# The last chunk's probability sums shared between VectorE and GpSimd, and the first chunk's maxima counted out anew

## Chip, cores and metric

One core of a Trainium2 chip runs the whole program. The metric is device time in microseconds, as the median of several executions. The profile comes from one more execution, with the hardware profiler.

## What is computed

The reference is one pre-norm block: x plus attention plus a mixture of experts, both on the layer-normed x. S = 2048 tokens, D = 128, 16 heads of 64, T5-like relative position bias, no causal mask, and 14 experts of which each token takes one. All in float32.

```python
q = heads(hidden_states @ Wq); k = heads(hidden_states @ Wk); v = heads(hidden_states @ Wv)
scores = jnp.einsum('bhqd,bhkd->bhqk', q, k)
scores = scores + bias                      # rel_emb[bucket(key - query)]
attn = jax.nn.softmax(scores.astype(jnp.float32), axis=-1)
out = jnp.einsum('bhqk,bhkd->bhqd', attn, v)
out = out @ Wo
...
logits = x @ router_w; assignments = jnp.argmax(logits, axis=-1)
hid = gelu(x @ w1[e] + b1[e], approximate=False); all_out = hid @ w2[e] + b2[e]
moe_out = selected expert's output * its softmax weight
...
x = x + attention(xn) + moe(xn)
```

## The kernel before

**Tiling.** The 16 heads are taken as PAIRS = 8 pairs. A pair goes through CH = 4 chunks of 512 queries, a chunk through 16 units u, one tile of 128 keys each (UNITS = 64 a pair), in BLOCKS = 8 blocks of BLOCK = 2 units. For a unit TensorE forms the scores of both heads in one of two PSUM buffers `sc` (eight matmuls, line 705); VectorE adds the position bias where queries and keys are near (line 1263); ScalarE takes the exponential into one of RING = 8 buffers `probs` (line 1031, or lines 1028 and 1029 with one bias per head); TensorE multiplies the probabilities of the block before with the values into `ob` (line 711).

**The sums.** The softmax denominators need the sum of a chunk's probabilities over its 16 key tiles. GpSimd adds the tiles up in `p_sum[c % 2]`, 128x1024: at u = 1 tiles 0 and 1 (line 611), from u = 2 on one tile to what is there (line 614), fifteen additions a chunk. Semaphore `p_summed` counts them, by two at the first. ScalarE, ahead of an exponential that reuses a ring buffer, waits until `probs_used` (the values) and `p_summed` say that it is free. Once the sum is whole, `denominators` on TensorE (line 720) takes 32 matmuls with a column of ones, VectorE the reciprocal `rden`, TensorE spreads it over the rows (line 728), VectorE multiplies it with the stored output (`normalise`, line 1269), TensorE projects (line 737), and VectorE adds the result to `y` (line 1274). In every chunk but the last these are tasks of the next chunk's blocks 3, 4 and 6, between its matmuls. For the last chunk they stand at the end of the program, one behind another, and the transfer of `y` to `out` follows.

**VectorE in the last chunk.** It has no maxima left there. It adds the biases in blocks 0 to 2, the chunk before's reciprocal (block 3), normalise (block 4) and projected rows (block 6), and in blocks 4 to 7 four additions of the weighted expert outputs `xn` (records name the tile `xs`) to `y`, 128x512 in SBUF (line 1346).

**The first maxima.** Row maxima of the scores are formed in advance, a chunk ahead: 16 tasks a chunk, each two matmuls into the one PSUM buffer `mb` (line 688) and on VectorE either one reduction (line 1215) or, where the bias is near, two fused additions with maximum (line 1220). TensorE forms the next only when VectorE is through with the last (`mb_done`). Chunk 0 of pair 0 forms all 16 of chunk 1, FIRST_MAXES[b] of them in block b: the first ahead of the block's scores, the last behind them, and a middle one, where there are three, between the two units. In the same chunk VectorE chooses the experts (block 0, `choose`) and works out the tokens' places (block 4, `places`, lines 1135 to 1154), both behind the maxima of their block in its order. TensorE's other tasks in `pb` there are KEY (block 1), QRY (2), PREFIX (3) and KEY (5).

**What sets the order.** Each engine's program is written out by hand as a fixed sequence. Transfers go through SP's queue, but for the scatter and the gather of tokens, which stand in GpSimd's queue between its additions.

Of the kernel before, what the change touches and what calls it, by code (L numbers as in the profile page):

```python
# [11 lines left out]
P = 128  # L12
# [104 lines left out]
MAXES = len(MAX_ORDER[0])  # L117
EARLY = 2

FIRST_MAXES = (2, 1, 3, 3, 2, 3, 2)  # L120


def max_tasks(first, last):
# [77 lines left out]
def group_at(kind, m):  # L201

    return next(pb_at(i, (kind, m)) for i in range(PAIRS) if (kind, m) in PB_TASKS[i].values())

# [39 lines left out]
def build(nc, x, wq, wk, wv, wo, rel_emb, router_w, w1, b1, w2, b2, consts, out):  # L246
    ctx = ExitStack()
    with ctx:
# [112 lines left out]
        exp_done = sem("exp_done")  # L361
        probs_used = sem("probs_used")
        p_summed = sem("p_summed")
        o_stored = sem("o_stored")
        mb_ready = sem("mb_ready")
        mb_done = sem("mb_done")
# [191 lines left out]
        @block.gpsimd  # L558
        def _(pool):
            filled = [0]  # L560

            def fill(ap, value):
                if filled[0]:
                    pool.wait_ge(fixed_set, filled[0])
                pool.memset(ap, value).then_inc(fixed_set, 1)
                filled[0] += 1

            fill(epst[:, :], EPS)
            fill(ones[:, :], 1.0)
            fill(hot[:, 0:PADS, :], 0.0)  # L570
            for p in range(2):
                fill(seen[p][:, 0:PADS, :], 0.0)
                fill(ntiles[p][:, 0:PADS], 0.0)
            fill(mcol[:, :, :], 0.0)
            fill(one_row[:, :].bitcast(F32), 0.0)
            for h in range(2):
                fill(one_row[h * HALF:h * HALF + 1, :].bitcast(F32), 1.0)
            fill(zeros[:, :], 0.0)
            pool.memset(pool_mark[:, 0:1], 0.0).then_inc(p_summed, RING)


            pool.wait_ge(hot_done, 1)
            for d in range(4):
                a, b, w = hot if d == 0 else seen[1 - d % 2], seen[d % 2], 1 << d
                if d:
                    pool.wait_ge(seen_done, d)
                pool.tensor_tensor(b[:, PADS:, :], a[:, PADS:, :], a[:, PADS - w:PADS + T - w, :],
                                   ALU.add).then_inc(seen_done, 1)

            def bases():  # L590

                pool.wait_ge(ntiles_done, 1)
                for d in range(4):
                    a, b, w = ntiles[d % 2], ntiles[(d + 1) % 2], 1 << d
                    if d:
                        pool.wait_ge(ntiles_done, d + 1)
                    pool.tensor_tensor(b[:, PADS:], a[:, PADS:], a[:, PADS - w:PADS + E - w], ALU.add).then_inc(ntiles_done, 1)
                pool.wait_ge(ntiles_done, 5)
                pool.tensor_scalar(base[:, :], ntiles[0][:, PADS - 1:PADS + E - 1], float(P), -1.0,
                                   ALU.mult, ALU.add).then_inc(base_done, 1)  # L600

            def sum_probs(i, c, u):

                if u == 0:
                    return
                n = UNITS * i + T * c + u
                r = T * c + u
                s = p_sum[c % 2]
                pool.wait_ge(exp_done, n + 1)
                if u == 1:  # L610
                    pool.tensor_tensor(s[:, :, :], ring(r - 1)[:, :, :], ring(r)[:, :, :], ALU.add).then_inc(p_summed, 2)  # L611
                    return
                pool.wait_ge(p_summed, RING + n)
                pool.tensor_tensor(s[:, :, :], s[:, :, :], ring(r)[:, :, :], ALU.add).then_inc(p_summed, 1)  # L614

            def scatter(t):

                if t == 0:
                    pool.wait_ge(zeros_out, 16)
                    pool.wait_ge(slots_done, 1)  # L620
                pool.indirect_dma_start(xs_dram, bass.IndirectOffsetOnAxis(ap=slot_u[:, t:t + 1], axis=0),
                                        xn[:, t, :], None).then_inc(scattered, 16)

            def gather(t):

                if t == 0:
                    pool.wait_ge(ys_out, 16 * XG)
                pool.indirect_dma_start(xn[:, t, :], None, ys_dram,  # L628
                                        bass.IndirectOffsetOnAxis(ap=slot_u[:, t:t + 1], axis=0)).then_inc(gathered[t // TC], 16)

            for i in range(PAIRS):
                for c in range(CH):
                    for u in range(T):
                        sum_probs(i, c, u)
                        if (i, c, u) == (0,) + BASES_AFTER:
                            bases()
                        unit = UNITS * i + T * c + u

                        t, rest = divmod(unit - T, SCATTER_STEP)
                        if not rest and 0 <= t < T:  # L640
                            scatter(t)
                        t, rest = divmod(unit - GATHER_FROM, GATHER_STEP)
                        if not rest and 0 <= t < T:
                            gather(t)
# [7 lines left out]
        def _(pe):  # L652
# [59 lines left out]
                                   start=(u == 0), stop=(u == T - 1), tile_position=(0, h * HALF))  # L712
                mm.then_inc(probs_used, 1)

            def denominators(c):
                for h in range(2):
                    for t in range(TC):
                        for half in range(2):
                            at = t * P + half * HALF
                            mm = pe.matmul(pb[rows(half), h * TC + t:h * TC + t + 1], p_sum[c % 2][:, h, at:at + HALF],  # L720
                                           ones[:, 0:1], start=True, stop=True, tile_position=(0, half * HALF))
                return mm

            def spread():
# [114 lines left out]
            def pb_task(i, par, first, last, c, b, slot):  # L839
# [7 lines left out]
                if kind == KEY:  # L847
                    if m == 0:

                        pe.wait_ge(w_in[1 - par], 24 * (i + (3 if par else 2)))  # L850
                    mm = project_in(pb, KEY, m, 1 - par)
                elif kind == QRY:
                    further, chunk = pair_of(m)
                    mm = project_in(pb, QRY, chunk, par if not further else 1 - par)
                elif kind == VAL:
                    mm = values_in(pb, m, wqkv[:, 1 - par, VAL, :])
                elif kind == DEN:

                    pe.wait_ge(p_summed, RING + UNITS * i + T * c)
                    mm = denominators(m % CH)  # L860
                elif kind == SPREAD:
                    mm = spread()
                elif kind == PREFIX:
                    pe.wait_ge(seen_done, 4)
                    mm = counts()
                elif kind == PROJ:
                    if m == 0:
                        pe.wait_ge(wo_in[par], 8 * (i + (1 if par else 2)))
                    mm = project_out(wo_sb[:, 1 - par if m < 0 else par, :])
                elif kind == MROW:  # L870
                    pe.wait_ge(mcol_done, CH * i + m + 1)
                    mm = maxima_row()
                elif kind == SORTED:
                    if m == 0:
                        pe.wait_ge(xs_in, 16)
                    mm = turned_tokens(m)
                elif kind == HID:
                    pe.wait_ge(w1_in, 32 * tiles_of(m // 2)[-1] + 32)
                    mm = hidden(m)
                else:  # L880
                    pe.wait_ge(w2_in, 32 * tiles_of(m)[-1] + 32)
                    pe.wait_ge(h_done, m + 1)
                    mm = outputs(m)
# [54 lines left out]
            for k in range(BLOCK):  # L938
                values(1, CH - 1, T - BLOCK + k)
            pe.wait_ge(pb_done, pb_before(PAIRS))  # L940
            pe.wait_ge(p_summed, RING + UNITS * PAIRS)
            denominators(CH - 1).then_inc(pb_ready, 1)
            pe.wait_ge(pb_done, pb_before(PAIRS) + 1)
            spread().then_inc(pb_ready, 1)
            pe.wait_ge(pb_done, pb_before(PAIRS) + 2)
# [3 lines left out]
        def _(act):  # L949
# [65 lines left out]
            def exponential(i, first, c, u):  # L1015
# [6 lines left out]
                    act.wait_ge(scores_ready, n + 1)  # L1022
                if not (first and c == 0 and u < RING):
                    act.wait_ge(probs_used, n + 1 - RING)
                    act.wait_ge(p_summed, n + 1)
                p, s = ring(T * c + u), sc[u % 2]
                if right_based(c, key_tile(u)):
                    act.activation(p[:, 0, :], s[:, 0, :], ACT.Exp, bias=near_right[0])  # L1028
# [68 lines left out]
        def _(dve):  # L1097
# [156 lines left out]
            def near(i, c, u):  # L1254
# [5 lines left out]
                if (c, u) == NEAR_UNITS[0]:  # L1260
# [2 lines left out]
                dve.tensor_tensor(s[:, :, a:b], s[:, :, a:b], e_near[:, :, version, col:col + b - a],  # L1263
                                  ALU.add).then_inc(near_added, 1)

            def normalise(stored):

                dve.wait_ge(o_stored, stored)
                return dve.tensor_tensor(o_norm[:, :], pb[:, :], o_raw[:, :], ALU.mult)
# [6 lines left out]
            def pair(i, par, first, last):  # L1276
# [15 lines left out]
                for c in range(CH):  # L1292
                    for b in range(BLOCKS):
# [6 lines left out]
                        for k in range(2):  # L1300
# [32 lines left out]
                            elif kind == OUT:  # L1333
# [2 lines left out]
                                dve.tensor_tensor(xs[:, TC * m:TC * m + n, :],  # L1336
                                                  pb[:, 0:n * P].rearrange("p (j d) -> p j d", d=D),
                                                  b2_t[:, 0:n, :], ALU.add).then_inc(pb_done, 1)
                        if last and c == CH - 1 and b >= BLOCKS - CH:

                            q = b - (BLOCKS - CH)
# [79 lines left out]
```

## Time and profile before

| what | value |
|---|---|
| median of 3 runs | 1407.17 us (1407.02 to 1408.65) |
| profiled execution: its own time | 1408.34 us |
| profiled execution: span | 1406.5 us, mean granted clock 0.992 |
| TensorE matmul busy | 1367.0 us (97%) |
| GpSimd busy | 1181.6 us (84%) |
| VectorE busy | 887.0 us (63%) |
| ScalarE busy | 703.1 us (50%) |

The span runs from the first to the last instruction of the profiled execution; 1.84 us of that execution's own time lie outside it. Busy shares are averages over the whole span. A granted clock of 1.00 is TensorE's 2.4 GHz, 0.50 its 1.2 GHz.

### The profile page before, as it was taken

How to read it: one execution, taken by the hardware profiler on the slowest of the kernel's cores; microseconds unless marked ns; L12 is line 12 of the kernel's file. 1: busy time of each engine (PE TensorE's matmuls, PEld its weight loads, DVE VectorE, ACT ScalarE, POOL GpSimd, SP SyncE). 2: the span in 40 equal slices, each digit the busy share in tenths (PEclk: the TensorE clock that was granted, in tenths of full speed). 3: DMA queues.
4: the chain of work that ended last, by engine and by line, in shares of the span. 5: the costliest groups of instructions: out<-in, count | busy, mean ns of one | idle time of the engine just before them, and what ended most of it. 6: DMA issues, size and time to landing. Idle time of an engine off the chain costs nothing.

```text
span 1406.5 us, 26836 instructions
## 1 busy us (share of the span) xinstructions
PE 1367.0 (97%) x10675; PEld 772.6 (55%) x10675; DVE 887.0 (63%) x1870; ACT 703.1 (50%) x1077; POOL 1181.6 (84%) x538
## 2 busy tenths in 40 slices
PE   6899999999999999999999999999999999999995
PEld 2445555555555555555555556555655555555553
DVE  7676665666567666666666666666665666667632
ACT  2455445544455545544455544465455554455461
POOL 0489999998988888889877887778788999999996
PEclk9999999999999999999999999999999999999997
DMA  6000100001000031001001122111120001000001
GB/s 173 0 3 14 44 31 5 9 1 34 24 3 7 1 119 31 3 7 34 23 15 40 27 70 68 31 39 31 35 70 3 7 7 38 27 5 7 5 1 30
DMA packets 50733, 39.61 MB, mean 28 GB/s; under 512 B 12112, under 2 KB 46928, under 8 KB 50608
## 3 DMA queue, kind: packets, MB, share of 16 engines
q1 hardware_dynamic: 49584, 35.80, 8.9%
q0 software_dynamic: 1024, 2.10, 0.5%
q8 instruction: 84, 1.38, 0.4%
q14 instruction: 41, 0.34, 0.1%
HBM read 31.84 MB, written 6.05 MB: 27 GB/s over the span
## 4 chain that ended last, share of the span: by engine, by line
PE 79%; POOL 13%; DVE 3%; issue 2%; ACT 2%; POOLq 0%; DMA 0%; SPq 0%; DVEq 0%; ACTq 0%
PE sc L705 27%; PE ob L711 26%; POOL p_sum L614 11%; PE mb L688 10%; PE pb L672 4%; PE pb L720 2%; PE pb L737 2%; PE pb L681 2%; PE pb L728 2%; DVE mx L1215 1%; PE pb L696 1%; PE pb L824 1%; PE pb L834 1%; POOL p_sum L611 1%; POOL xs L628 1%
## 5 line engine op out<-in xcount | busy, mean ns | idle before, releaser
L614 POOL TENSOR_TENSOR p_sum<-p_sum,probs 128x1024 f32<-128x1024 f32 x448 | 1067.8, 2384 | 134.4 <-ACT probs L1029 59.0
L1215 DVE TENSOR_REDUCE mx<-mb 128x2 f32<-128x1024 f32 x331 | 404.7, 1223 | 209.6 <-PE mb L688 209.4
L711 PE MATMUL ob<-probs,v_sb 128*64 128x512 f32 x2048 | 487.7, 597 | 0.0
L1031 ACT ACTIVATE probs<-sc 128x1024 f32<-128x1024 f32 x256 | 248.6, 1023 | 330.5 <-PE sc L705 183.0
L1028 ACT ACTIVATE probs<-sc,e_near 128x512 f32<-128x512 f32 x256 | 176.3, 689 | 296.6 <-PE sc L705 175.9
L1220 DVE CUSTOM_DVE_ANT_0 mb<-mb,max_tables_sb 128x512 f32<-128x512 f32 x346 | 232.8, 710 | 111.9 <-issue 111.7
L711 PEld LDWEIGHTS ob<-probs,v_sb 128*64 128x64 f32 x2048 | 134.8, 137 | 199.7 <-issue 190.1
L688 PE MATMUL mb<-k_hi,q_hi 64*128 64x512 f32 x1008 | 229.6, 450 | 10.2 <-DVE mx L1215 5.4
L688 PEld LDWEIGHTS mb<-k_hi,q_hi 64*128 64x128 f32 x1008 | 94.6, 184 | 215.6 <-issue 117.8
L705 PE MATMUL sc<-q_hi,k_hi 64*128 64x512 f32 x1024 | 203.2, 393 | 0.0
L705 PE MATMUL sc<-q_lo,k_hi 64*128 64x512 f32 x1024 | 202.5, 391 | 0.0
L705 PE MATMUL sc<-m_row,one_row 64*128 64x512 f32 x1024 | 202.0, 389 | 0.0
L705 PE MATMUL sc<-q_hi,k_lo 64*128 64x512 f32 x1024 | 202.0, 390 | 0.0
L1029 ACT ACTIVATE probs<-sc,e_near 128x512 f32<-128x512 f32 x256 | 175.9, 687 | 0.0
L1263 DVE TENSOR_TENSOR sc<-sc,e_near 128x436 f32<-128x436 f32 (+2 forms) x176 | 108.7, 638 | 26.7 <-PE sc L705 24.6
L705 PEld LDWEIGHTS sc<-q_hi,k_lo 64*128 64x128 f32 x1024 | 96.9, 185 | 21.8
L705 PEld LDWEIGHTS sc<-m_row,one_row 64*128 64x128 f32 x1024 | 96.7, 185 | 22.0
L705 PEld LDWEIGHTS sc<-q_lo,k_hi 64*128 64x128 f32 x1024 | 96.8, 185 | 21.6
L705 PEld LDWEIGHTS sc<-q_hi,k_hi 64*128 64x128 f32 x1024 | 96.9, 186 | 18.6 <-issue 3.2
L611 POOL TENSOR_TENSOR p_sum<-probs 128x1024 f32<-128x1024 f32 x32 | 76.4, 2388 | 23.0 <-ACT probs L1029 22.9
L672 PE MATMUL pb<-wide,wqkv 128*64 128x512 f32 x240 | 66.5, 633 | 0.0
L1220 DVE DVE_READ_ACCUMULATOR2_ANT mx<- 128x1 f32 x352 | 49.3, 140 | 0.0
(117 smaller groups left out, 777.2 us busy)
## 6 DMA issues: line engine op xcount, KB each, us to landing
max_tables_sb<-bias_by_distance SPq DMA_DIRECT2D x16, 576.0 KB, 4.2
w_sb<-in_L_ffn_w SPq DMA_DIRECT2D x58, 128.0 KB, 2.2
e_near<-bias_by_distance SPq DMA_DIRECT2D x16, 384.0 KB, 4.2
sorted_tokens<-zeros SPq DMA_DIRECT2D x1, 1856.0 KB, 11.4
b_t<-in_L_ffn_b SPq DMA_DIRECT2D x29, 64.0 KB, 3.0
sorted_outputs<-xs SPq DMA_DIRECT2D x7, 256.0 KB, 3.6
y<-in_L_attn_hidden_states SPq DMA_DIRECT2D x4, 256.0 KB, 3.3
out<-y SPq DMA_DIRECT2D x4, 256.0 KB, 2.2
```

The costliest lines, as they stand in the source:

```text
L611: pool.tensor_tensor(s[:, :, :], ring(r - 1)[:, :, :], ring(r)[:, :, :], ALU.add).then_inc(p_summed, 2)
L614: pool.tensor_tensor(s[:, :, :], s[:, :, :], ring(r)[:, :, :], ALU.add).then_inc(p_summed, 1)
L672: mm = pe.matmul(bank[rows(h), :], wqkv[:, wpar, kind, rows(h)], tokens[:, c * QB:(c + 1) * QB], start=True, stop=True, tile_position=(0, ...
L688: mm = pe.matmul(bank[:, h, :], q_hi[rows(h), t * P:(t + 1) * P], k_hi[kpar][rows(h), (CH - 1 - b) * QB:(CH - b) * QB], start=True, stop=T ...
L705: mm = pe.matmul(sc[u % 2][:, h, :], k[rows(h), :], q[rows(h), :], start=(n == 0), stop=(n == len(terms) - 1), tile_position=(h * HALF, 0))
L711: mm = pe.matmul(ob[rows(h), :], v_sb[vpar][:, u, rows(h)], ring(T * c + u)[:, h, :], start=(u == 0), stop=(u == T - 1), tile_position=(0, ...
L1028: act.activation(p[:, 0, :], s[:, 0, :], ACT.Exp, bias=near_right[0])
L1029: act.activation(p[:, 1, :], s[:, 1, :], ACT.Exp, bias=near_right[1]).then_inc(exp_done, 1)
L1031: act.activation(p[:, :, :], s[:, :, :], ACT.Exp).then_inc(exp_done, 1)
L1215: dve.tensor_reduce(mx[c % 2][:, :, at, b], bank[:, :, :], AX.X, ALU.max).then_inc(mb_done, 1)
L1220: r = dve.tensor_tensor_reduce(bank[:, h, :], bank[:, h, :], e_max[h][:, col:col + QB], 1.0, LOW, ALU.add, ALU.max, accum_out=mx[c % 2][:, ...
L1263: dve.tensor_tensor(s[:, :, a:b], s[:, :, a:b], e_near[:, :, version, col:col + b - a], ALU.add).then_inc(near_added, 1)
```

## The change

In the last chunk of the last pair GpSimd adds up only the even units (2 with 0, then 4 to 14), into `p_sum[1]`. VectorE adds up the odd ones (3 with 1, then 5 to 15) into `p_sum[0]`, which is free once the chunk before has its denominators. ODD_SUMS says in which block VectorE adds which units; they stand behind the block's tasks and ahead of its addition to `y`. A new semaphore `odd_summed` counts them, and ScalarE's wait for a ring buffer asks the count of the engine that reads it. The last denominators accumulate both tiles in PSUM, so they are 64 matmuls instead of 32. Beside that FIRST_MAXES becomes (2, 2, 2, 3, 1, 3, 3).

```diff
-FIRST_MAXES = (2, 1, 3, 3, 2, 3, 2)
+FIRST_MAXES = (2, 2, 2, 3, 1, 3, 3)
...
+ODD_SUMS = {3: (3,), 4: (5, 7), 5: (9, 11), 6: (13,), 7: (15,)}
+LAST_CHUNK = CH * PAIRS - 1
+
+
+def sums_for(n):
+
+    chunk, u = divmod(n, T)
+    if chunk < LAST_CHUNK:
+        return n + 1, 0
+    return (T * chunk + u // 2 + 1, 0) if u % 2 == 0 else (0, u // 2 + 1)
...
+        odd_summed = sem("odd_summed")
...
@@ sum_probs, GpSimd
                 s = p_sum[c % 2]
+                if CH * i + c == LAST_CHUNK:
+                    if u % 2:
+                        return
+                    pool.wait_ge(exp_done, n + 1)
+                    if u == 2:
+                        pool.tensor_tensor(s[:, :, :], ring(r - 2)[:, :, :], ring(r)[:, :, :], ALU.add).then_inc(p_summed, 2)
+                        return
+                    pool.wait_ge(p_summed, RING + T * LAST_CHUNK + u // 2)
+                    pool.tensor_tensor(s[:, :, :], s[:, :, :], ring(r)[:, :, :], ALU.add).then_inc(p_summed, 1)
+                    return
...
@@ denominators, TensorE
-            def denominators(c):
+            def denominators(sums):
                 for h in range(2):
                     for t in range(TC):
-                        for half in range(2):
...
+                        for n, part in enumerate(sums):
+                            for half in range(2):
+                                at = t * P + half * HALF
+                                mm = pe.matmul(pb[rows(half), h * TC + t:h * TC + t + 1], part[:, h, at:at + HALF],
+                                               ones[:, 0:1], start=(n == 0), stop=(n == len(sums) - 1),
+                                               tile_position=(0, half * HALF))
...
-                    mm = denominators(m % CH)
+                    mm = denominators([p_sum[m % 2]])
...
@@ end of TensorE's program
-            pe.wait_ge(p_summed, RING + UNITS * PAIRS)
-            denominators(CH - 1).then_inc(pb_ready, 1)
+            pe.wait_ge(p_summed, RING + UNITS * PAIRS - T // 2)
+            pe.wait_ge(odd_summed, T // 2)
+            denominators(p_sum).then_inc(pb_ready, 1)
...
@@ exponential, ScalarE
-                    act.wait_ge(p_summed, n + 1)
+                    even, odd = sums_for(n - RING)
+                    if even:
+                        act.wait_ge(p_summed, RING + even)
+                    if odd:
+                        act.wait_ge(odd_summed, odd)
...
@@ VectorE
+            def sum_odd(i, c, u):
+
+                n = UNITS * i + T * c + u
+                s = p_sum[(c + 1) % 2]
+                dve.wait_ge(exp_done, n + 1)
+                if u == 3:
+                    dve.tensor_tensor(s[:, :, :], ring(T * c + 1)[:, :, :], ring(T * c + 3)[:, :, :],
+                                      ALU.add).then_inc(odd_summed, 2)
+                    return
+                dve.wait_ge(odd_summed, u // 2)
+                dve.tensor_tensor(s[:, :, :], s[:, :, :], ring(T * c + u)[:, :, :], ALU.add).then_inc(odd_summed, 1)
...
+                        if last and c == CH - 1 and b in ODD_SUMS:
+                            for u in ODD_SUMS[b]:
+                                sum_odd(i, c, u)
                         if last and c == CH - 1 and b >= BLOCKS - CH:
```

## Rows read from the trace of the kernel before

**Rows 1.** The page's chain that ended last: shares of the span

```profile
PE 79%; POOL 13%; DVE 3%; issue 2%; ACT 2%; POOLq 0%; DMA 0%; SPq 0%; DVEq 0%; ACTq 0%
```

**Rows 2.** Chain in order of time, its end: start us, us, what

```profile
1391.27 2.35 POOL p_sum L614
...
1396.23 1.89 PE pb L720 x32
...
1398.40 2.00 PE pb L728 x16
...
1401.17 2.00 PE pb L737 x16
```

**Rows 3.** Timeline of TensorE and GpSimd, end: start us, us, engine, line, operation

```profile
1381.47 3.65 PE L711 MATMUL ob<-probs,v_sb 128*64 128x512 f32 x16
...
1360.04 36.05 POOL L614 TENSOR_TENSOR p_sum<-p_sum,probs 128x1024 f32<-128x1024 f32 x14
```

**Rows 4.** Busy by stretch: length, PE, PEld, DVE, ACT, POOL, clock, DMA, GB/s

```profile
79.00:79.50 0.50, 0.50 (x6) 0.04 (x2) 0.50 (x1) 0.00 (x0) 0.50 (x1) 0.74 0.00 0
82.00:83.00 1.00, 1.00 (x6) 0.30 (x4) 0.00 (x0) 0.51 (x2) 1.00 (x1) 0.68 0.00 0
1389.00:1390.00 1.00, 0.00 (x0) 0.00 (x0) 0.00 (x0) 0.00 (x0) 1.00 (x1) 0.98 0.00 0
1390.00:1391.00 1.00, 0.00 (x0) 0.00 (x0) 0.00 (x0) 0.00 (x0) 1.00 (x1) 0.50 0.00 0
```

**Rows 5.** Chain in order of time, denominators and spread in mid-kernel

```profile
111.29 1.03 PE pb L720 x32
...
116.60 1.02 PE pb L728 x16
```

**Rows 6.** Timeline of TensorE, first chunk

```profile
78.05 0.50 PE L688 MATMUL mb<-k_hi,q_hi 64*128 64x512 f32 x2 [2.06 <-DVE mx L1215]
...
82.36 2.03 PE L711 MATMUL ob<-probs,v_sb 128*64 128x512 f32 x8
...
88.86 0.50 PE L688 MATMUL mb<-k_hi,q_hi 64*128 64x512 f32 x2
```

**Rows 7.** Timeline of VectorE, first chunk

```profile
52.68 0.69 DVE L1220 CUSTOM_DVE_ANT_0 mb<-mb,max_tables_sb 128x512 f32<-128x512 f32 x1
...
70.73 1.23 DVE L1215 TENSOR_REDUCE mx<-mb 128x2 f32<-128x1024 f32 x1 [1.35 <-PE mb L688]
...
73.94 0.39 DVE L1135 TENSOR_TENSOR pb<-pb,base 128x224 f32<-128x224 f32 x1
...
76.78 1.22 DVE L1215 TENSOR_REDUCE mx<-mb 128x2 f32<-128x1024 f32 x1
...
86.00 1.58 DVE L1263 TENSOR_TENSOR sc<-sc,e_near 128x436 f32<-128x436 f32 x2
```

**Rows 8.** Timeline of VectorE from 1372 to 1374

```profile
1370.45 2.88 DVE L1346 TENSOR_TENSOR y<-xs,y 128x512 f32<-128x512 f32 x1
```

**Rows 9.** Chain in order of time, GpSimd's additions in the last chunk

```profile
1370.12 2.67 POOL p_sum L614
...
1372.92 2.65 POOL p_sum L614
```

**Rows 10.** Timeline of ScalarE, exponentials of units 8 to 15

```profile
1367.15 1.94 ACT L1031 ACTIVATE probs<-sc 128x1024 f32<-128x1024 f32 x2 [1.74 <-PE sc L705]
1371.94 1.94 ACT L1031 ACTIVATE probs<-sc 128x1024 f32<-128x1024 f32 x2 [2.84 <-PE sc L705]
1375.87 1.96 ACT L1031 ACTIVATE probs<-sc 128x1024 f32<-128x1024 f32 x2 [1.98 <-PE sc L705]
1380.65 1.95 ACT L1031 ACTIVATE probs<-sc 128x1024 f32<-128x1024 f32 x2 [2.83 <-PE sc L705]
```

**Rows 11.** Timeline of VectorE, last chunk

```profile
1364.26 0.21 DVE L1311 RECIPROCAL rden<-pb 128x8 f32<-128x8 f32 x1 [5.52 <-PE pb L720]
1369.10 0.69 DVE L1269 TENSOR_TENSOR o_norm<-pb,o_raw 128x512 f32<-128x512 f32 x1 [4.64 <-PE pb L728]
```

More of the change, by code:

```diff
@@ L713, in values @@
                 mm.then_inc(probs_used, 1)
-            def denominators(c):
+            def denominators(sums):
                 for h in range(2):
                     for t in range(TC):
-                        for half in range(2):
-                            at = t * P + half * HALF
-                            mm = pe.matmul(pb[rows(half), h * TC + t:h * TC + t + 1], p_sum[c % 2][:, h, at:at + HALF],
-                                           ones[:, 0:1], start=True, stop=True, tile_position=(0, half * HALF))
+                        for n, part in enumerate(sums):
[4 more added lines that the diff above has]
+                                               tile_position=(0, half * HALF))
                 return mm
```

## The prediction

> **What bounds the kernel now.** I read the chain that ended last first. By shares it is TensorE's for 79% and GpSimd's for 13% [rows 1], so most of the span is matmul after matmul, and what is to be asked is where the other engines get into the chain. Its last pieces answer that [rows 2]: GpSimd's additions into p_sum, then the denominators on TensorE, the spread, the projection, with short VectorE pieces between. The timeline says since when TensorE had been waiting [rows 3]. Its last values matmuls run from 1381.47 to 1385.12, while GpSimd works through fourteen additions in one run from 1360.04 to 1396.09 and is released by nothing but itself. So TensorE stands still for 11.1 us, from 1385.12 to 1396.23, until the last four or five additions are in. Next I read the granted clock in narrow stretches [rows 4]: it is full until nearly 1390 and 0.50 (1.2 GHz) after that, so what follows the wait also runs at the lower of its two levels. The same 32 denominator matmuls take 1.89 us at the end and 1.03 us in mid-kernel, the 16 of the spread 2.00 and 1.02 [rows 2, 5]. The first chunk is the other place. TensorE stops there for 2.06 us ahead of the thirteenth maximum, because VectorE did the experts' places (73.94 to 76.8) before it reached the maximum ahead of it [rows 6, 7], and the clock is down to 0.50 soon after: the row from 79.0 has 0.74 and the one from 82.0 has 0.68, so from about 79.25 to 82.65 [rows 4].
>
> **The sums of the last chunk.** Removed from GpSimd: eight of its fifteen additions there (u = 1 goes, 2 takes its place, and 3 to 15 odd go). It keeps seven. VectorE gets seven additions of 128x1024 with both inputs and the output in SBUF. No row shows that form. The nearest one is L1346, the same operation on 128x512: it lasts 2.88 us where it began beside a GpSimd addition [rows 8]. Read against the chain, this is mostly a wait. It began at 1370.45, the GpSimd addition beside it ended at 1372.79, and it ended 0.54 later, at 1373.33; the GpSimd addition that began at 1372.92 took 2.65, where an undisturbed one takes 2.35 [rows 2, 8, 9]. So I cost an addition of 1024 on VectorE at twice 0.54, 1.08 us, plus what is left of a GpSimd addition in progress, and one on GpSimd that meets it at the VectorE end plus 2.25 us (1375.57 less 1373.33). The bounds are 1.08 and, with a whole GpSimd addition of 2.4 ahead of it, 3.48 us.
>
> The page "SBUF — State Buffer" of the Trainium skill, section "Who interferes with whom", says that a VectorE instruction with two SBUF inputs contends with a GpSimd one that reads SBUF and that the loser waits out the whole instruction. By that rule the GpSimd addition would take its full 2.35 after VectorE's end, 0.1 more than the row shows, and the sum would end 0.1 us later at each meeting.
>
> Now the order in time, estimated from the ends of the exponentials, two of 0.97 us in each row [rows 10], which come from TensorE's pace and stay where they are. The times are those of the profile before. GpSimd is 1 us behind at the start of the chunk, and has caught up by unit 6. VectorE: the reciprocal ends at 1364.47 [rows 11], the sum of 1 and 3 is done by 1366.9. Exponential 9 starts at 1368.12 and needs it for its ring buffer: covered by 1.2 us. Normalise runs as before, 1369.10 to 1369.79 [rows 11]. GpSimd takes unit 8 from 1368.2 to 1370.6, so sum 5 ends at 1371.7 and sum 7 at 1372.9; the y addition ends at 1373.4, unit 10 on GpSimd at 1375.65, sum 9 at 1376.7, sum 11 at 1377.85, unit 12 at 1380.1, the second y addition at 1380.65, the projected rows at 1381.3 (3.5 us late: nobody on TensorE waits for them but the last denominators), sum 13 at 1382.4, unit 14 at 1384.65, the third y addition at 1385.2. Exponentials 13 and 15 need sums 5 and 7, which are 5 and 9 us early. Sum 15, whose probabilities are ready at 1382.6, is thus behind the third y addition in VectorE's queue and ends at 1386.3. The denominators start at about 1386.4 and not at 1396.23: **-9.8 us**. The fourth y addition lies beside them. Were VectorE's additions never held, they would start at 1385.15, when the values end (-1.3 more).
>
> The denominators double, 64 matmuls for 32: 2 x 1.03 = 2.06 us at full clock against 1.89 now, **+0.2**; at the lower level 3.78, +1.9. Spread and projection (the same number of matmuls, both 2.00 now) give 0.98 each if the clock stays. The clock fell 4.9 us after TensorE stopped at 1385.12, and about 3.2 us after it stopped at 76.0, though the work had gone on [rows 4, 6]. Here it stops at 1385.1, with 64 matmuls of one column and two more gaps to follow, so I expect it to fall between 1388 and 1390, before or during the spread. I take a quarter of the 1.96, **-0.5**; bounds 0 and -1.96. Reciprocal, normalise, the last addition and the transfer to `out` are unchanged.
>
> **The first maxima.** With (2,2,2,3,1,3,3) nothing is added: sixteen tasks still, their order unchanged, and no transfer moves. The fourth maximum moves ahead of KEY: TensorE has to wait there until VectorE, which does the routing choice first and begins the third maximum at 52.68 [rows 7], is through with that one. That is about 1.2 us, my estimate from two pieces like the row's 0.69; the two waits behind it, where three maxima stood in block 2, go for it, so I take the seventh to start when it did. The tenth starts at 70.2 as now; the values of units 6 and 7 follow, and the eleventh starts at 74.2. VectorE meanwhile does the tenth (70.73 to 71.96 [rows 7]) and the places at once, 71.95 to 74.8, under work of TensorE. Then the eleventh, 1.22 us, to 76.05. The twelfth, thirteenth and fourteenth follow with waits of about 0.5, 0.4 and nothing, and the values of units 8 and 9 start at 79.3, against 82.36 [rows 6]: 3 us early, part of it because the clock now stays up. Block 6 gives back half: three maxima of 1.22 and two near additions of 0.79 [rows 7] on VectorE fill 5.3 us where TensorE has 4.2 of scores, maxima and values, waits of 0.6 and 0.7. By this count the first maximum of block 7 starts at 87.4, against 88.86 [rows 6]: **-1.45 us**, bounds 0 (block 6 gives all back) and -3. From there TensorE has no gap to lose it in until the end, and GpSimd is left no more to do there than before.
>
> **Sum.** -9.8 + 0.2 - 0.5 - 1.45 = -11.6 us. The profiled execution has a span of 1406.5 and a time of its own of 1408.34: 1396.8. Its time is 1.17 above the median of the runs shown, 1407.17, so the median comes to 1395.6, 0.8% faster. No change and a gain can be told apart from about 0.2%, 2.8 us.
>
> **Rivals.** (a) The clock is low from the denominators on: the tail saves 9.8 - 1.9 = 7.9 and the whole 9.35, 1397.8. For it: both stops were followed by a fall [rows 4]. Against: the clock stayed up for 3.2 and 4.9 us after them, and 3.2 us from 1385.1 is past most of the denominators. (b) The first chunk gives nothing: its blocks of three maxima outlast the matmuls beside them by more than I count, and the 2.06 us come back in small waits; 1407.17 - 10.15 = 1397.0. (c) VectorE finds GpSimd idle, the sums are in by 1385.15 and the clock stays: -1.3 - 1.46 on the forecast, 1392.8. For it: GpSimd has only seven additions left, at 2.4 us each 17 us of the chunk. Against: the third y addition stands ahead of sum 15.
>
> (d) The other side: every VectorE addition waits out a GpSimd one. From 1364.5, seven sums of 3.48, three y additions of 2.94 and 1.4 us of other work end at 1399.1, the denominators begin 2.9 us later than now and double at low clock (+1.9); less 1.45 that is +3.3, 1410.5. It decides once the queue ahead of the last sum takes over 31 us where I count 22. Against it: after 1364.5 GpSimd has only units 6 to 14, five additions, and can't hold ten of VectorE's. "Perfetto Trace Analysis" of the Trainium skill, section "Optimizing Scalar/DVE Operations", gives this rule: moving work between these two engines might not help, because they share a read port. (e) It doesn't do what it says: the sums end where they did, since the last y addition or a transfer was the end; nothing in rows 2 and 3 speaks for it; 1407.
>
> **Chances.** Forecast 0.62, (a) 0.13, (b) 0.11, (c) 0.10, (d) 0.02, (e) 0.02. The predicted time is the forecast's. The range reaches down to (c), 1392.5, and up to (a) and (b) together, 1399.3. Faster by over 0.2%: 0.96; within: 0.02; slower: 0.02.
>
> **What would show it.** The last denominators start within 1 to 2 us of the values' end, 64 of them. The last GpSimd addition ends about when the values do, and VectorE's last sum after it. VectorE's sums last 1.1 us where GpSimd is idle and up to 3.5 where not. In the first chunk the places follow the tenth maximum, the wait of 2.06 is gone, and the values of units 10 and 11 start 1.4 us early. I would be wrong if a sum that an exponential needs came late (ScalarE in the last chunk waits for odd_summed), if VectorE's queue ran past 1388, or if the waits of block 6 were longer than 0.7.

## The result, and the profile after

The changed kernel takes 1397.1 us (median of 6, 1396.36 to 1398.34) against 1407.7 in the same comparison: ratio 0.9923, interval 0.9912 to 0.9934, 10.6 us less. A second comparison gave 1397.12 against 1408.41, ratio 0.9912, 0.9896 to 0.9927. The ratios are worked out over all executions and not from the two medians, and can differ from the quotient of the medians by some 0.001. The profiled execution has a span of 1394.5 us and a time of its own of 1396.36. In it line 735 is the values' line (711 before), 745, 754 and 763 are denominators, spread and projection, 712 the maxima on TensorE, 1303 and 1307 VectorE's sums, 1392 its additions to `y`, 631 GpSimd's.

The shares of the chain first. GpSimd, 13% before [rows 1], is out of it:

```profile
PE 93%; DVE 4%; ACT 2%; issue 1%; DMA 0%; SPq 0%; DVEq 0%; ACTq 0%
```

The end of the chain, against [rows 2]. Two of VectorE's sums, 9 and 11, stand in it with 3.41 and 3.34 us. The last piece ahead of the denominators is VectorE's sum 15; the 64 denominators take 2.05 us and the spread 1.12 (full clock), the projection 2.00 as before:

```profile
1371.73 3.41 DVE p_sum L1307
1375.24 3.34 DVE p_sum L1307
...
1383.60 1.22 DVE p_sum L1307
...
1384.96 2.05 PE pb L745 x64
...
1387.29 1.12 PE pb L754 x16
...
1389.18 2.00 PE pb L763 x16
```

The timeline of TensorE, VectorE and GpSimd in the last chunk, against [rows 3, 8, 9, 11]:

```profile
1379.63 3.65 PE L735 MATMUL ob<-probs,v_sb 128*64 128x512 f32 x16
...
1362.57 2.47 DVE L1303 TENSOR_TENSOR p_sum<-probs 128x1024 f32<-128x1024 f32 x1
...
1367.88 3.33 DVE L1307 TENSOR_TENSOR p_sum<-p_sum,probs 128x1024 f32<-128x1024 f32 x2
...
1371.73 6.84 DVE L1307 TENSOR_TENSOR p_sum<-p_sum,probs 128x1024 f32<-128x1024 f32 x2
...
1379.70 1.21 DVE L1307 TENSOR_TENSOR p_sum<-p_sum,probs 128x1024 f32<-128x1024 f32 x1
1380.84 2.84 DVE L1392 TENSOR_TENSOR y<-xs,y 128x512 f32<-128x512 f32 x1
...
1361.60 2.36 POOL L631 TENSOR_TENSOR p_sum<-p_sum,probs 128x1024 f32<-128x1024 f32 x1 [1.02 <-ACT probs L1062]
...
1371.22 2.83 POOL L631 TENSOR_TENSOR p_sum<-p_sum,probs 128x1024 f32<-128x1024 f32 x1 [2.42 <-ACT probs L1062]
1375.14 2.36 POOL L631 TENSOR_TENSOR p_sum<-p_sum,probs 128x1024 f32<-128x1024 f32 x1 [1.09 <-ACT probs L1062]
1379.93 3.19 POOL L631 TENSOR_TENSOR p_sum<-p_sum,probs 128x1024 f32<-128x1024 f32 x1 [2.43 <-ACT probs L1062]
```

The values end at 1383.28 and the denominators begin at 1384.96: TensorE stands for 1.68 us and not 11.1. VectorE's sums are long where GpSimd adds: the pair from 1371.73 takes 6.84 us, since GpSimd's additions of 1371.22 and 1375.14 are beside it. Sum 13, from 1379.70, has none beside it at its start and takes 1.21. And the third addition to `y` from 1380.84 lasts 2.84, because GpSimd's addition of unit 14, from 1379.93 to 1383.12, holds it; sum 15 stands behind it.

The first chunk, TensorE and VectorE, against [rows 6, 7]:

```profile
54.27 0.40 PE L712 MATMUL mb<-k_hi,q_hi 64*128 64x512 f32 x2
...
75.89 0.50 PE L712 MATMUL mb<-k_hi,q_hi 64*128 64x512 f32 x2 [0.38 <-DVE mx L1246]
...
77.72 0.51 PE L712 MATMUL mb<-k_hi,q_hi 64*128 64x512 f32 x2 [0.40 <-DVE mx L1246]
...
79.06 1.89 PE L735 MATMUL ob<-probs,v_sb 128*64 128x512 f32 x8
...
82.84 0.50 PE L712 MATMUL mb<-k_hi,q_hi 64*128 64x512 f32 x2 [0.55 <-DVE mx L1246]
...
84.67 0.50 PE L712 MATMUL mb<-k_hi,q_hi 64*128 64x512 f32 x2 [0.39 <-DVE mx L1246]
...
86.96 0.51 PE L712 MATMUL mb<-k_hi,q_hi 64*128 64x512 f32 x2
...
71.62 0.39 DVE L1166 TENSOR_TENSOR pb<-pb,base 128x224 f32<-128x224 f32 x1
```

The wait of 2.06 us is gone. The places (from 71.62) now follow the tenth maximum, and what is left in blocks 5 and 6 are small waits: 0.38, 0.40, 0.55, 0.39. The clock by stretches (the third number from the end), against [rows 4]:

```profile
48.00:51.00 3.00, 1.68 (x8) 0.86 (x8) 1.70 (x3) 2.88 (x5) 0.00 (x0) 0.50 0.00 0
51.00:54.00 3.00, 3.00 (x16) 2.34 (x16) 2.93 (x11) 1.30 (x3) 1.17 (x2) 0.51 0.03 5
1386.00:1388.00 2.00, 1.70 (x47) 1.61 (x46) 0.21 (x1) 0.00 (x0) 0.00 (x0) 1.00 0.03 8
1388.00:1390.00 2.00, 1.21 (x16) 0.96 (x14) 0.69 (x1) 0.00 (x0) 0.00 (x0) 0.63 0.00 0
```

The clock is low from before 48 until nearly 54 (in the profile before it is full from about 48.5 on), full behind that through the whole first chunk, full again over the last denominators, and it falls between the spread and the projection, at about 1388.5. In the second profile of the changed kernel it falls at about 1386.3, within the denominators, and they and the spread take longer (its chain):

```profile
1384.97 2.51 PE pb L745 x64
1387.77 2.00 PE pb L754 x16
```

### The profile page after: what moved, and what is told of

The parts are those of the page before. It is cut to its first block, busy times and chain, and to the rows that moved or that the text cites. A ratio compares the mean times of both kernels' runs of the same rounds, so it can differ in the third digit from the quotient of the medians.

```text
span 1394.5 us, 26898 instructions
## 1 busy us (share of the span) xinstructions
PE 1366.4 (98%) x10707; PEld 772.5 (55%) x10707; DVE 896.8 (64%) x1877; ACT 703.2 (50%) x1077; POOL 1162.2 (83%) x530
## 4 chain that ended last, share of the span: by engine, by line
PE 93%; DVE 4%; ACT 2%; issue 1%; DMA 0%; SPq 0%; DVEq 0%; ACTq 0%
PE sc L729 32%; PE ob L735 31%; PE mb L712 12%; PE pb L696 4%; PE pb L745 2%; PE pb L763 2%; PE pb L754 2%; PE pb L705 2%; DVE mx L1246 2%; PE pb L720 1%; PE pb L850 1%; PE pb L860 1%; DVE p_sum L1307 1%; ACT probs L1060 1%; DVE k_lo L1236 0%
## 5 line engine op out<-in xcount | busy, mean ns | idle before, releaser
L638 POOL TENSOR_TENSOR p_sum<-p_sum,probs 128x1024 f32<-128x1024 f32 x434 | 1033.1, 2380 | 131.2 <-ACT probs L1060 57.5
```

## Experiments

**The parts alone.** The sums without the maxima, twice: the changed kernel with the old counts, as the diff shows. And the maxima without the sums: the kernel before with the new counts, the same line the other way round.

```diff
-FIRST_MAXES = (2, 2, 2, 3, 1, 3, 3)
+FIRST_MAXES = (2, 1, 3, 3, 2, 3, 2)
```

> The changed kernel with the old FIRST_MAXES, so the sums' part alone. If the two parts add up, the tail gives what it gives in the changed kernel: denominators 1.7 us behind the values' end and not 11.1, 64 matmuls in 2.05 us, spread and projection together about 0.9 us shorter, in all -10.2 us on before, ratio 0.9928. Rival: the earlier end comes in part from the first chunk only through the clock's phase, and this kernel alone shows -8.5 or less. The wait of 2.06 us in the first chunk is back in its trace.

> The sums' part alone once more, to stand beside the two halves of the new counts on the same chip. By the profiles it should have the widest spread of the three and lie 1.5 to 3 us above the changed kernel.

> The kernel before with the new FIRST_MAXES alone. My working: TensorE reaches the first maximum of block 7 some 1.3 to 1.9 us earlier. The end is GpSimd's run of additions. Theory A: that run keeps TensorE's pace (it is released by exponentials before it fills up), so the whole gain of 1.3 to 1.9 us arrives at the end, ratio 0.9988. Theory B: GpSimd is saturated from the first chunks on by the scatter and then by the gather, so the earlier start is lost in its queue and the ratio is 1.000.

Sums alone: 1398.56 us, ratio 0.9925 (0.9913 to 0.9937), 10.1 us, and again 1398.49, 0.9924. Maxima alone: 1406.26 against 1408.7, ratio 0.9982 (0.9973 to 0.9990), 2.4 us. So nearly all of the gain is the sums', and the maxima's gain gets through a GpSimd that works without a pause at the end: theory A, and more than it asked for. The second run of the sums alone lies 1.4 us over the changed kernel, just short of the 1.5 to 3 expected, and its spread of 1.9 us is not the widest. The parts don't simply add: 10.1 and 2.4 are 12.5 us, the two comparisons of the whole gave 10.6 and 11.3, and on top of the sums the maxima are worth only that 1.4. The medians of the kernel before differ by 1 us from one comparison to another (1407.7 to 1408.7), so part of this is noise; the rest isn't settled. The timeline of TensorE in the kernel with the maxima alone shows its wait for GpSimd to be as long as before (10.97 against 11.1 us), so GpSimd kept pace:

```profile
1394.13 1.87 PE L720 MATMUL pb<-ones,p_sum 128*64 128x1 f32 x32 [10.97 <-POOL p_sum L614]
```

and the one with the sums alone has the old wait in the first chunk:

```profile
79.97 0.49 PE L712 MATMUL mb<-k_hi,q_hi 64*128 64x512 f32 x2 [2.05 <-DVE mx L1246]
```

**Where the first chunk gains.** The new counts split in two halves, on the changed kernel; the first of them was run twice:

```diff
-FIRST_MAXES = (2, 2, 2, 3, 1, 3, 3)
+FIRST_MAXES = (2, 1, 3, 3, 1, 3, 3)   # new counts in blocks 4 to 6 alone
...
+FIRST_MAXES = (2, 2, 2, 3, 2, 3, 2)   # new counts in blocks 1 and 2 alone
```

> The changed kernel once more, to stand beside the others of this call on the same chip. The first result is a ratio of 0.9923 with an interval of 0.9912 to 0.9934; the same is expected.

> The changed kernel with the old counts in blocks 1 and 2 of the first chunk: FIRST_MAXES (2, 1, 3, 3, 1, 3, 3). The prediction took the moved fourth maximum as worth nothing (a wait of 1.2 us ahead of it against two of 0.6 behind) and all of the 1.45 us as coming from the places' own block. So the same time as the changed kernel within 0.3 us. Rival: the one long wait also costs in clock, or saves one, and the two differ by 0.5 us or more.

> The new counts in blocks 4 to 6 alone once more, FIRST_MAXES (2, 1, 3, 3, 1, 3, 3). In its first profile blocks 0 to 2 took 19.7 us with the clock low up to 54. If that is what cost it, its times spread over 2 to 3 us again from one execution to the next, and lie 0 to 2.5 us above the changed kernel; below the sums alone by what blocks 3 to 6 give, 0.4 to 1.9.

> The changed kernel with the new counts in blocks 1 and 2 only: FIRST_MAXES (2, 2, 2, 3, 2, 3, 2). In the profiles so far blocks 0 to 2 took 17.3 to 18.0 us with the new counts and 17.6 to 19.7 with the old, the long ones where the clock was low up to 53.7; blocks 3 to 6 took 24.4 with the new and 24.8 to 26.3 with the old. So this one lies between the sums alone and the changed kernel: 0.5 to 1.7 us above the changed kernel, with little spread from blocks 0 to 2.

Blocks 4 to 6 alone took 1399.75 us (five runs, 1397.41 to 1400.51) and the second time 1397.30 (1396.83 to 1399.16); blocks 1 and 2 alone 1397.92 (1397.46 to 1398.38); both together 1397.12 (1396.41 to 1397.71). Blocks 4 to 6 alone had been expected within 0.3 us of the changed kernel; the first time they were 2.6 over it, the second 0.2. That is one kernel with two medians 2.4 us apart, so the profiles tell more than the medians. Measured from TensorE's first maximum of block 0 to that of block 3, and from there to that of block 7:

| kernel | counts in blocks 1, 2 | blocks 0 to 2, us | counts in 4 to 6 | blocks 3 to 6, us |
|---|---|---|---|---|
| before | old | 17.57 | old | 26.06 |
| sums alone, twice | old | 19.60, 18.00 | old | 26.30, 26.34 |
| the two fillers (below) | old | 18.11, 19.66 | old | 24.81, 26.30 |
| blocks 4 to 6 alone, twice | old | 19.65, 18.16 | new | 24.42, 24.41 |
| blocks 1 and 2 alone | new | 17.92 | old | 25.61 |
| changed, and again | new | 17.96, 17.28 | new | 24.41, 24.43 |
| maxima alone | new | 17.97 | new | 24.42 |

With the new counts blocks 3 to 6 hardly move, and blocks 0 to 2 lie between 17.3 and 18.0. With the old ones blocks 0 to 2 lie anywhere from 17.6 to 19.7: 19.6 or more in the three profiles where the clock is low until about 54, 18.2 or less where it is up by 51. Blocks 3 to 6 take 24.8 where the clock stays up behind the wait of 2.1 us, and 25.6 to 26.3 where it falls. Two rows show why for blocks 0 to 2. In the second run of the changed kernel the clock was up again by 49, and TensorE waits ahead of the fourth maximum as predicted:

```profile
53.95 0.50 PE L712 MATMUL mb<-k_hi,q_hi 64*128 64x512 f32 x2 [1.17 <-DVE mx L1251]
```

In the first profile of blocks 4 to 6 alone it was at 0.50 from 44 until just past 54:

```profile
52.00:54.00 2.00, 2.00 (x12) 1.51 (x12) 1.93 (x8) 0.84 (x3) 0.95 (x2) 0.50 0.00 0
```

There, the scores of block 1 take as long as VectorE's choice and third maximum, so a fourth maximum behind them would have had no wait; instead two waits of 0.58 came in block 2. What the moved maximum is worth therefore depends on the clock: 0.3 us (17.57 to 17.28) with it up by 49, 1.7 us (19.65 to 17.96) with it low until about 54. Each figure compares two executions with nearly the same stretch of low clock.

**The third addition to `y` behind sum 15.**

```diff
+Y_ADDS = {4: (0,), 5: (1,), 6: (), 7: (2, 3)}
...
-                            q = b - (BLOCKS - CH)
...
+                            for q in Y_ADDS[b]:
...
```

> The changed kernel with the third addition to y moved from block 6 to behind the last odd sum, beside the fourth. Theory A (the prediction's: sum 15 stands behind the third y addition in VectorE's queue and nothing else holds it): the denominators begin right behind the values, -1.6 us. Theory B (GpSimd's addition of unit 14, which runs then, holds whatever VectorE has next, so sum 15 only takes the y addition's place in that wait): sum 15 ends at GpSimd's end plus 1.1, -0.6 us.

1395.83 us, ratio 0.9906 (0.9893 to 0.9919), 1.3 us under the changed kernel (in another comparison, with 1408.7 for the kernel before). The timeline of TensorE, VectorE and GpSimd:

```profile
1378.98 3.65 PE L736 MATMUL ob<-probs,v_sb 128*64 128x512 f32 x16
1383.71 2.03 PE L746 MATMUL pb<-ones,p_sum 128*64 128x1 f32 x64 [1.07 <-DVE p_sum L1308]
...
1379.06 4.51 DVE L1308 TENSOR_TENSOR p_sum<-p_sum,probs 128x1024 f32<-128x1024 f32 x2
...
1379.27 3.21 POOL L632 TENSOR_TENSOR p_sum<-p_sum,probs 128x1024 f32<-128x1024 f32 x1 [2.42 <-ACT probs L1063]
```

The values end at 1382.63, the denominators begin at 1383.71: the wait went from 1.67 to 1.07, by 0.6, theory B's figure. Sums 13 and 15 are the pair from 1379.06. The second began when the first was done, and ended at 1383.57, 1.1 us after GpSimd's addition (1379.27 to 1382.48). It was not the queue alone that held sum 15, but GpSimd's addition of unit 14, which itself had waited for sum 13. The rest of the 1.3 us is not the edit's as far as the profiles show: the values of this profile end 0.65 us earlier than the changed kernel's (1382.63 against 1383.28), and half of that is there before the first chunk's first maximum. Its clock falls during the spread, which takes from the gain.

**All sums on VectorE.**

```diff
-ODD_SUMS = {3: (3,), 4: (5, 7), 5: (9, 11), 6: (13,), 7: (15,)}
+ODD_SUMS = {2: (1, 2, 3), 3: (4, 5), 4: (6, 7), 5: (8, 9, 10, 11), 6: (12, 13), 7: (14, 15)}
...
-    return (T * chunk + u // 2 + 1, 0) if u % 2 == 0 else (0, u // 2 + 1)
+    return 0, u + 1
...
                 if CH * i + c == LAST_CHUNK:
-                    if u % 2:
-                        return
...
                     return
...
-            pe.wait_ge(p_summed, RING + UNITS * PAIRS - T // 2)
-            pe.wait_ge(odd_summed, T // 2)
-            denominators(p_sum).then_inc(pb_ready, 1)
+            pe.wait_ge(odd_summed, T)
+            denominators([p_sum[(CH - 1) % 2]]).then_inc(pb_ready, 1)
...
-                s = p_sum[(c + 1) % 2]
+                s = p_sum[c % 2]
...
```

VectorE adds tiles 0 and 1 first and then one tile at a time, all into one buffer; GpSimd adds nothing in that chunk, and the last denominators are 32 matmuls again.

> All fifteen additions of the last chunk on VectorE, none on GpSimd; 32 last denominators instead of 64. If the long additions on VectorE are waits for GpSimd's and nothing else, every addition of 128x1024 from block 3 on lasts 1.2 us and every y addition 0.68, and fifteen of 1.2 fit the chunk: the last sum is in ahead of the values' end, the denominators begin with it and take 1.03, so -2.6 us on the changed kernel, -3.5 if the clock then stays up over the projection, ratio to before 0.990. Rival: VectorE becomes the bound with 18 us of sums more, its bias additions, reciprocal or normalise come late and TensorE waits in blocks 3 to 5: no gain on the changed kernel, or a loss.

1392.45 us (1392.36 to 1392.86), ratio 0.9883 (0.9868 to 0.9898): 4.7 us under the changed kernel (in another comparison, with 1408.7 for the kernel before) and the fastest of all. Timeline of VectorE and TensorE:

```profile
1370.71 5.21 DVE L1298 TENSOR_TENSOR p_sum<-p_sum,probs 128x1024 f32<-128x1024 f32 x4
...
1380.11 2.55 DVE L1298 TENSOR_TENSOR p_sum<-p_sum,probs 128x1024 f32<-128x1024 f32 x2
...
1379.41 3.65 PE L727 MATMUL ob<-probs,v_sb 128*64 128x512 f32 x16
1382.89 1.05 PE L737 MATMUL pb<-ones,p_sum 128*64 128x1 f32 x32
1384.25 1.09 PE L746 MATMUL pb<-ident,rden 128*64 128x128 f32 x16 [0.31 <-DVE rden L1393]
1386.14 1.09 PE L755 MATMUL pb<-wo_sb,o_norm 128*64 128x128 f32 x16 [0.79 <-DVE o_norm L1303]
```

Four sums take 5.21 us, two 2.55: 1.3 and 1.28 each, against the 3.4 of each of the changed kernel's pair. Without GpSimd's additions the waits are gone, which shows what they were. The last sum ends at 1382.66, ahead of the values' end (1383.06), the 32 denominators follow without a wait, and with no stop of over 0.8 us in this tail the clock stays up over spread and projection (1.09 and 1.09). Against the changed kernel's profile that is 1.68 of wait, 1.0 of denominators and 0.9 of projection, 3.6 us. That profile is one where the clock fell late. In the seven profiles of kernels with this same end (the changed one, the sums alone and the halves of the counts) denominators, spread and projection take 5.2 to 6.5 us together in the chain, 5.9 in the middle one, against 5.2 in it: some 0.7 us of the rest. What remains of the 4.7 then is 0.4 us, which no run settles.

**Sum 3 a block later.**

```diff
-ODD_SUMS = {3: (3,), 4: (5, 7), 5: (9, 11), 6: (13,), 7: (15,)}
+ODD_SUMS = {4: (3, 5, 7), 5: (9, 11), 6: (13,), 7: (15,)}
```

> The changed kernel with the first odd sum (tiles 1 and 3) moved from block 3 to block 4, behind normalise. The prediction counted it as covered by 1.2 us only. Theory A: that cover is what keeps ScalarE going, since exponential 9 needs tile 1's buffer. Now it waits until about 1370.0 of the changed kernel's profile instead of starting at 1366.3, the scores of unit 11 come 1 us late and VectorE's sums behind it too: +1 to +3 us on the changed kernel. Rival: the ring of eight and TensorE's backlog absorb it, 0.

1398.99 us, ratio 0.9926 (0.9912 to 0.9939), 1.9 us over the changed kernel. Timeline of VectorE, ScalarE and TensorE:

```profile
1367.43 2.00 DVE L1303 TENSOR_TENSOR p_sum<-probs 128x1024 f32<-128x1024 f32 x1
...
1369.55 1.94 ACT L1062 ACTIVATE probs<-sc 128x1024 f32<-128x1024 f32 x2 [3.64 <-DVE p_sum L1303]
...
1370.63 0.49 PE L729 MATMUL sc<-q_hi,k_hi 64*128 64x512 f32 x2 [1.00 <-ACT probs L1062]
...
1385.78 3.25 PE L745 MATMUL pb<-ones,p_sum 128*64 128x1 f32 x64 [1.71 <-DVE p_sum L1307]
```

Exponential 9 waits 3.64 us for VectorE's sum, and TensorE 1.00 for ScalarE. The cover was real and as thin as counted: in the changed kernel's profile sum 3 ends at 1365.04 and exponential 9 starts at 1366.3. Against the second profile of the changed kernel, the values end 0.8 us later and the denominators last 0.8 longer, 3.25 against 2.49, which together are nearly the 1.6 us between these two executions. The second half goes with where the clock fell; that wasn't tried by itself.

**The clock by itself.** The kernel before, with matmuls that nobody reads while TensorE waits for GpSimd's last additions; 40 rounds of two, then 47:

```diff
+            for k in range(40):
+                for h in range(2):
+                    pe.matmul(sc[k % 2][:, h, :], k_hi[1][rows(h), 0:P], q_hi[rows(h), 0:QB],
+                              start=True, stop=True, tile_position=(h * HALF, 0))
             pe.wait_ge(p_summed, RING + UNITS * PAIRS)
```

> The kernel before with 80 matmuls of 512 columns into the idle scores buffers while TensorE waits for GpSimd's last additions; by the scores' rate, eight in 0.93 us, they last 9.3 of the 11.1 us, and nothing reads them. GpSimd's end doesn't move. If the lower granted clock is what makes the last denominators 1.89, the spread 2.00 and the projection 2.00, it now stays at full over them and they take 1.03, 1.02 and 1.02: -2.8 us, ratio 0.998. Rival: they are slow for being alone at the end, with a semaphore ahead of each, whatever the clock: no gain.

> As the filler kernel before it, with 94 matmuls instead of 80: they end about 0.3 us ahead of GpSimd's last addition and not 1.9 us. There the clock fell 2.1 us after the filler's last matmul and nothing was gained. Theory: it is TensorE's stop that costs the clock, so without one the denominators, the spread and the projection run at full: 1.03, 1.02 and 1.02, or the projection at 2.00 if the short gaps between them count as well: -1.8 to -2.8 us, ratio 0.998. Rival: the end is slow whatever precedes it.

With 80 matmuls: 1407.85 us against 1408.41, ratio 0.9994 (0.9984 to 1.0004), nothing that can be told from noise; -2.8 us had been expected. The filler ended 1.95 us ahead of GpSimd, and the clock fell at about 1395.9, just as the denominators began (timeline, then stretches):

```profile
1384.39 9.37 PE L943 MATMUL sc<-q_hi,k_hi 64*128 64x512 f32 x80
1395.70 1.77 PE L720 MATMUL pb<-ones,p_sum 128*64 128x1 f32 x32 [1.95 <-POOL p_sum L614]
```

```profile
1394.00:1395.00 1.00, 0.00 (x0) 0.00 (x0) 0.00 (x0) 0.00 (x0) 1.00 (x1) 1.00 0.00 0
1396.00:1397.00 1.00, 1.00 (x23) 1.00 (x22) 0.00 (x0) 0.00 (x0) 0.00 (x0) 0.50 0.00 0
```

With 94 the stop was 0.40 us. The clock stayed, and the last three groups ran at full:

```profile
1398.28 1.10 PE L720 MATMUL pb<-ones,p_sum 128*64 128x1 f32 x32 [0.40 <-POOL p_sum L614]
1399.69 1.09 PE L728 MATMUL pb<-ident,rden 128*64 128x128 f32 x16 [0.31 <-DVE rden L1360]
1401.57 1.09 PE L737 MATMUL pb<-wo_sb,o_norm 128*64 128x128 f32 x16 [0.79 <-DVE o_norm L1273]
```

1.10, 1.09 and 1.09, some 2.5 us less than the three groups of [rows 2]. So it is the clock that makes these groups slow, and not their place at the end. The times are 1407.59 against 1408.41, 0.8 us by the medians; the ratio over all executions is 0.9987 (0.9978 to 0.9996), which is 0.6 to 3.1 us. Both kernels have the first chunk's old counts, whose spread lies over it; so how much of the 2.5 us arrives in every execution isn't settled.

## Why the prediction was right, and where it was off

It said 1395.6 (1392.5 to 1399.3) and 0.8% faster; the median is 1397.1, 0.77% faster. By the profiled executions, from which the sum was made, it said 1396.8 and 1396.36 was measured: 12.0 us for 11.6. That this agrees so well is in part luck. Term by term the two profiles give 9.4 us for the wait, -0.2 for the denominators, 0.9 for the spread and 1.3 for the first chunk, and 0.6 us that no term stands for: in the profile after, TensorE reaches the first maximum that much earlier, ahead of anything that was changed. In the other profiles that start lies anywhere from 44.27 to 45.75, whatever the kernel, so this is the execution. TensorE's timelines, before and after:

```profile
45.23 0.80 PE L688 MATMUL mb<-k_hi,q_hi 64*128 64x512 f32 x2 [0.69 <-ACT m_row L973]
```

```profile
44.59 0.80 PE L712 MATMUL mb<-k_hi,q_hi 64*128 64x512 f32 x2 [0.69 <-ACT m_row L1000]
```

The forecast of the median missed by 1.5 us the other way, in its last step: 1.17 us were taken off because the profile before lay that far above its median, but the profile after lay 0.74 below its own. That is 1.9 us, less the 0.4 by which the profile itself was faster than said. Where an execution lies among its kind is not carried over by a change.

Times below of the profile after are put into the frame of before by adding 1.84 us, the difference of the values' ends.

1. **The bound.** TensorE waited on GpSimd's additions alone at the end. Taking eight of them off it took 9.4 us of the wait (11.11 less 1.68); predicted 9.8. The sums alone give nearly the whole gain, 10.1 us. The doubled denominators cost 0.16 us (2.05 less 1.89) for 0.2.

2. **VectorE's price.** Behind a GpSimd addition the price of 1.08 us is right: sum 3 ends at 1365.04, 1.08 after GpSimd's addition of 1361.60, and sum 15 in the kernel with the moved `y` addition 1.09 after GpSimd's. Undisturbed, a sum takes 1.21 to 1.3 us and a `y` addition 0.68, not 1.08 and 0.54. The price was taken from the end of a wait, and there 0.13 to 0.14 us of a whole instruction are missing. The waits were taken from [rows 8, 9] and are there, and they go when GpSimd adds nothing. GpSimd's addition of unit 14 takes 3.19 beside sum 13, and ends 2.21 after that sum does (1380.91); the prediction had 2.25, and an undisturbed one takes 2.36. The Trainium skill's page "SBUF — State Buffer" has it in "Who interferes with whom" that the loser waits out the whole instruction. The trace agrees with VectorE's 3.41 us, a GpSimd addition and 1.08 behind it; GpSimd's own 2.21 is 0.15 short of the full one that the prediction took from that rule.

3. **The order in time.** Sum 9 at 1377.0 (predicted 1376.7), unit 14 on GpSimd at 1384.96 (1384.65), sum 15 at 1386.66 (1386.3). One meeting went the other way: sum 11 should have slipped in ahead of unit 12 and end at 1377.85. Both were ready within 0.1 us, GpSimd was first, and it ended at 1380.4. It should have cost little, as VectorE would else have waited for GpSimd in the addition to `y` behind it; no run tried the other order. Naming that addition as what holds sum 15 was half of the reason: the last GpSimd addition would have held it too.

4. **The clock in the tail.** A quarter of 1.96 us was taken as given back. The spread came at 1.12 and the projection at 2.00, so 0.88. The second profile of the changed kernel has 2.51, 2.00 and 2.00. The fall comes anywhere from the denominators to the projection, at 1386.3 and 1388.5 in these two, and in all seven profiles with this end the projection is at the lower level. In the middle one of the seven the three groups take 5.9 us, as much as in the kernel before; the forecast had 5.6. So the bounds were the right thing to say and the quarter was a guess. Rival (a) is thus nearly another execution of the same kernel: 1397.8, and the second profiled one took 1397.71.

5. **The first maxima.** The step that failed is "the two waits behind it go for it, so I take the seventh to start when it did". That holds for a clock like the one in the profile before, where the counts gain 0.3 us. In other executions it is low until 54, and the old order then loses 1.7 us to the new. Blocks 3 to 6 gave 1.65 us (26.06 to 24.41) for the 1.45 predicted; the waits of block 6 were 0.55 and 0.39 for 0.6 and 0.7. The profile after happened to have the long low stretch, so its own difference, 43.63 to 42.37, is 1.26 us: blocks 0 to 2 lost 0.4 there (17.57 to 17.96).

6. **The rivals.** (b), nothing from the first chunk: the maxima alone give 2.4 us. (c), sums in time and full clock: not this kernel, but the one with all sums on VectorE, 1392.45 for the 1392.8 of (c). The two figures are as close by chance: (c) still had 64 denominators, and that kernel has 32, which is 1.0 us. (d), every addition waits out GpSimd's: five of the eleven did (sums 3, 5, 9 and 11 and the third addition to `y`); for all to do so GpSimd would have to add as often. The rule of the Trainium skill's page "Perfetto Trace Analysis", section "Optimizing Scalar/DVE Operations", is that moving work between these two engines might not help. It didn't decide here: the move gave 10 us, since GpSimd was late and VectorE had room, and 4.7 more, of which 1.7 was wait, where GpSimd was left nothing to contend with.

## What to carry to other kernels

Where a chain ends in an engine's backlog, ask first whether the whole of it fits on the faster engine for that stretch: sharing it between VectorE and GpSimd with both inputs in SBUF made each wait for the other here, left two partial sums and doubled the matmuls that read them. A stop of TensorE ahead of a short serial tail can be paid twice, once as a wait and again as clock: here 11.1 us, and then some 2.5 in the groups behind it. And read a gain of 1 us from several executions: the same order of work can be worth 0.3 or 1.7 us by where the clock is low.

## What the runs showed that I had not expected

The spread of the kernel before, 1406.6 to 1411.3 over these comparisons against 1396.4 to 1398.3 for the changed one, goes at least in part with its first chunk: by the old counts TensorE's way to block 7 took 42.9 to 46.0 us in five profiles, by the new ones 41.7 to 42.4 in six. The maxima alone bring twelve executions within 1.8 us, where seventeen of the kernel before in the same comparison spread over 4.6. But the sums alone, with the old counts, spread over no more than 2.2, in six executions, so the first chunk is not shown to be all of it. That the kernel would become steadier was no part of the prediction. And the filler that ends 1.95 us early gave nothing that could be measured: TensorE's clock fell 2.1 us after it, while with one that ends 0.4 us early it stayed at full until the projection was done.
